# Attention values of layers 2 to 4 formed key rows first and brought into place by transfers through device memory, with a first query group of one tile in layers 2 and 3

## The diff under test

In L = 1 to 3 the value products are made the other way round. `vt` multiplies Wv by the context (one product for each pair of heads, into VT), and `vk` multiplies VT by Wo, for 128 key rows at a time out of all 308, so that a key row holds all heads side by side (VK). `vout` sends the key rows to device memory (`vws`), and `vin` brings them back into VW, each group of 77 keys by itself. The bias is added when VK is written. The value part of `half`, `prod` and `fold`, the `vwt` and the `vwb` are gone. In L = 1 and 2 the query groups are of one, three, four, four and four tiles. The pieces stand in the plan as the diff shows.

```diff
 Q_GROUPS = {0: [(0, 1), (1, 4), (4, 8), (8, 12), (12, 16)],
-            **{L: [(0, 4), (4, 8), (8, 12), (12, 16)] for L in (1, 2, 3)}}
+            **{L: [(0, 1), (1, 4), (4, 8), (8, 12), (12, 16)] for L in (1, 2)},
+            3: [(0, 4), (4, 8), (8, 12), (12, 16)]}
...
 SECOND_LAYER = """
     back.0.0.0 X.0.34 U.0.33 H.0.32 D.0.31 X.0.35 U.0.34 H.0.33 D.0.32 X.0.36 U.0.35 H.0.34 D.0.33 X.0.37 U.0.36
-        H.0.35 D.0.34 X.0.38 U.0.37 H.0.36 D.0.35 U.0.38 H.0.37 D.0.36 H.0.38 D.0.37 D.0.38 half.1.0.0 prod.1.0.0
-        even.1.0.0 half.1.0.1 prod.1.0.1 even.1.0.1 fold.1.0.0 fold.1.0.1 fold.1.0.2 fold.1.0.3 fold.1.0.4
-        fold.1.0.5 fold.1.0.6 fold.1.0.7 fold.1.0.8 comb.0.0.0 comb.0.0.1 ln.q.1.0.0 back.0.0.1 back.0.1.0
-        back.0.1.1 fold.1.0.9 fold.1.0.10 fold.1.0.11 fold.1.0.12 fold.1.0.13 fold.1.0.14 ln.q.1.0.1 ln.q.1.0.2
-        ln.q.1.0.3 ln.q.1.0.4 ln.q.1.0.5 ln.q.1.0.6 fold.1.0.15 vwt.1.0.0 ln.q.1.0.7 comb.0.1.0 vwt.1.0.1 vwt.1.0.2
-        vwb.1.0 vwt.1.1.0 vwt.1.1.1 vwt.1.1.2 vwb.1.1 comb.0.1.1 vwt.1.2.0 vwt.1.2.1 vwt.1.2.2 ln.q.1.1.0 ln.q.1.1.1
-        vwb.1.2 vwt.1.3.0 ln.q.1.1.2 vwt.1.3.1 xt.q.1.0 vwt.1.3.2 E.1.0.0 E.1.0.1
+    H.0.35 D.0.34 X.0.38 U.0.37 H.0.36 D.0.35 U.0.38 H.0.37 D.0.36 H.0.38 D.0.37 D.0.38 vt.1.0 vt.1.1 vt.1.2 vt.1.3
+        vt.1.4 vt.1.5 vt.1.6 vt.1.7 vk.1.0.0 vk.1.0.1 vk.1.1.0 comb.0.0.0 comb.0.0.1
+        back.0.0.1 vout.1.0 back.0.1.0 back.0.1.1 ln.q.1.0.0 ln.q.1.0.1 vk.1.1.1
+    ln.q.1.0.2 ln.q.1.0.3 ln.q.1.0.4 ln.q.1.0.5 ln.q.1.0.6 ln.q.1.0.7 vk.1.2.0 vk.1.2.1 xt.q.1.0 comb.0.1.0 comb.0.1.1
+        ln.q.1.1.0 ln.q.1.1.1 E.1.0.0 ln.q.1.1.2 ln.q.1.1.3 ln.q.1.1.4 ln.q.1.1.5 ln.q.1.1.6 ln.q.1.1.7
+        E.1.0.1 vin.1.0 vout.1.1 vout.1.2 vout.1.3 vout.1.4 vout.1.5 back.0.2.0 back.0.2.1 vin.1.1 vin.1.2 vin.1.3
     S.1.0.0
     S.1.0.1
-    S.1.0.2 E.1.0.2 ln.q.1.1.3
+    S.1.0.2 E.1.0.2 xt.q.1.1
     S.1.1.0
     S.1.1.1 norm.1.0.0
-    S.1.1.2
-    S.1.2.0 load.L2v ln.q.1.1.4 E.1.1.0 E.1.1.1 ln.q.1.1.5 ln.q.1.1.6 ln.q.1.1.7
-    S.1.2.1 E.1.1.2 E.1.2.0 norm.1.0.1 norm.1.1.0 vwb.1.3 load.L2w T.1.0.0 xt.q.1.1 E.1.2.1 T.1.0.1 back.0.2.0
+    S.1.1.2 comb.0.2.0 comb.0.2.1 ln.q.1.2.0 ln.q.1.2.1 ln.q.1.2.2 ln.q.1.2.3
+    S.1.2.0 load.L2v ln.q.1.2.4 E.1.1.0 E.1.1.1 ln.q.1.2.5 ln.q.1.2.6 ln.q.1.2.7
+    S.1.2.1 E.1.1.2 E.1.2.0 norm.1.0.1 norm.1.1.0 load.L2w T.1.0.0 xt.q.1.2 E.1.2.1 T.1.0.1 back.0.3.0
         T.1.0.2
     S.1.2.2 E.1.2.2 norm.1.1.1
...
-    S.1.3.2 E.1.3.0 T.1.1.0 T.1.1.1 E.1.3.1 back.0.2.1 O.1.0 E.1.3.2 norm.1.2.0 norm.1.2.1 T.1.1.2 comb.0.2.0
+    S.1.3.2 E.1.3.0 T.1.1.0 T.1.1.1 E.1.3.1 back.0.3.1 O.1.0 E.1.3.2 norm.1.2.0 norm.1.2.1 T.1.1.2 comb.0.3.0
...
 THIRD_LAYER = """
-    back.1.0.0 half.2.0.0 prod.2.0.0 even.2.0.0 half.2.0.1 prod.2.0.1 even.2.0.1 fold.2.0.0 fold.2.0.1 fold.2.0.2
-        fold.2.0.3 fold.2.0.4 fold.2.0.5 fold.2.0.6 fold.2.0.7 fold.2.0.8 fold.2.0.9 comb.1.0.0 back.1.1.0
-        ln.q.2.0.0 ln.q.2.0.1 fold.2.0.10 fold.2.0.11 fold.2.0.12 fold.2.0.13 ln.q.2.0.2 ln.q.2.0.3 ln.q.2.0.4
-        ln.q.2.0.5 ln.q.2.0.6 ln.q.2.0.7 fold.2.0.14 fold.2.0.15 comb.1.1.0 ln.q.2.1.0 ln.q.2.1.1 vwt.2.0.0
-        vwt.2.0.1 vwt.2.0.2 vwb.2.0 xt.q.2.0 vwt.2.1.0 vwt.2.1.1 vwt.2.1.2 vwb.2.1 vwt.2.2.0 vwt.2.2.1 vwt.2.2.2
-        vwb.2.2 ln.q.2.1.2 vwt.2.3.0 vwt.2.3.1 vwt.2.3.2 vwb.2.3 load.L3v
+    back.1.0.0 back.1.1.0 vt.2.0 vt.2.1 vt.2.2 vt.2.3 vt.2.4 vt.2.5 vt.2.6 vt.2.7 vk.2.0.0 vk.2.0.1 vout.2.0
+    comb.1.0.0 ln.q.2.0.0 ln.q.2.0.1 comb.1.1.0 vk.2.1.0 vk.2.1.1 ln.q.2.0.2 ln.q.2.0.3 ln.q.2.0.4 ln.q.2.0.5
+        ln.q.2.0.6 ln.q.2.0.7
+    ln.q.2.1.0 ln.q.2.1.1 vk.2.2.0 xt.q.2.0 vk.2.2.1 ln.q.2.1.2 ln.q.2.1.3 ln.q.2.1.4 ln.q.2.1.5 ln.q.2.1.6 ln.q.2.1.7
+        back.1.2.0 vin.2.0 vout.2.1 vout.2.2 vout.2.3 vout.2.4 vout.2.5 vin.2.1 vin.2.2 vin.2.3 load.L3v
     S.2.0.0 E.2.0.0
     S.2.0.1 E.2.0.1
-    S.2.0.2 E.2.0.2
-    S.2.1.0 ln.q.2.1.3 E.2.1.0 ln.q.2.1.4
-    S.2.1.1 ln.q.2.1.5 E.2.1.1 ln.q.2.1.6 norm.2.0.0 ln.q.2.1.7
+    S.2.0.2 E.2.0.2 xt.q.2.1
+    S.2.1.0 comb.1.2.0 ln.q.2.2.0 ln.q.2.2.1 ln.q.2.2.2 ln.q.2.2.3 E.2.1.0 ln.q.2.2.4
+    S.2.1.1 ln.q.2.2.5 E.2.1.1 ln.q.2.2.6 norm.2.0.0 ln.q.2.2.7
     S.2.1.2 norm.2.0.1 E.2.1.2
...
-    S.2.3.1 xt.q.2.1 back.1.2.0 T.2.1.0 E.2.3.1 norm.2.2.0
+    S.2.3.1 xt.q.2.2 back.1.3.0 T.2.1.0 E.2.3.1 norm.2.2.0
...
-    S.2.4.1 comb.1.2.0 T.2.2.0 ln.q.2.2.0 E.2.4.1 ln.q.2.2.1 norm.2.3.0 ln.q.2.2.2
+    S.2.4.1 comb.1.3.0 T.2.2.0 ln.q.2.3.0 E.2.4.1 ln.q.2.3.1 norm.2.3.0 ln.q.2.3.2
...
 FOURTH_LAYER = """
-    load.L3b load.L3w ln.q.3.0.5 ln.q.3.0.6 ln.q.3.0.7 half.3.1.0 prod.3.1.0 even.3.1.0 xt.q.3.0 ln.q.3.1.0 ln.q.3.1.1
-        ln.q.3.1.2 fold.3.1.0 fold.3.1.1 fold.3.1.2 fold.3.1.3 ln.q.3.1.3 ln.q.3.1.4 ln.q.3.1.5 ln.q.3.1.6 ln.q.3.1.7
-        fold.3.1.4 fold.3.1.5 fold.3.1.6 fold.3.1.7 half.3.0.0 prod.3.0.0 even.3.0.0 xt.q.3.1 ln.q.3.2.0 ln.q.3.2.1
-        ln.q.3.2.2 fold.3.0.0 fold.3.0.1 fold.3.0.2 fold.3.0.3 ln.q.3.2.3 ln.q.3.2.4 ln.q.3.2.5 ln.q.3.2.6 ln.q.3.2.7
-        fold.3.0.4 fold.3.0.5 fold.3.0.6 fold.3.0.7 vwt.3.0.0 vwt.3.0.1 vwb.3.0 vwt.3.1.0 vwt.3.1.1 vwb.3.1 vwt.3.2.0
-        vwt.3.2.1 vwb.3.2 vwt.3.3.0 vwt.3.3.1 vwb.3.3
+    load.L3b ln.q.3.0.5 ln.q.3.0.6 ln.q.3.0.7 vt.3.0 vt.3.1 vt.3.2 vt.3.3 half.3.1.0 prod.3.1.0 even.3.1.0 vk.3.0.0
+        vk.3.1.0 xt.q.3.0 vk.3.2.0 vout.3.0 fold.3.1.0 fold.3.1.1 fold.3.1.2 fold.3.1.3 ln.q.3.1.0 ln.q.3.1.1
+        ln.q.3.1.2 fold.3.1.4 fold.3.1.5 ln.q.3.1.3 ln.q.3.1.4 ln.q.3.1.5 ln.q.3.1.6 ln.q.3.1.7 fold.3.1.6 fold.3.1.7
+        vin.3.0 vout.3.1 vout.3.2 vout.3.3 vout.3.4 vout.3.5 vin.3.1 vin.3.2 vin.3.3 load.L3w xt.q.3.1 ln.q.3.2.0
+        ln.q.3.2.1 ln.q.3.2.2 ln.q.3.2.3 ln.q.3.2.4 ln.q.3.2.5 ln.q.3.2.6 ln.q.3.2.7
     S.3.0.0 E.3.0.0
...
-    VWT = put("VWT", [P, NB, 16 * KEYS], at=at_s)
+    VT = put("VT", [P, 8, BK], at=at_s + 12 * C0)
...
+    VK = {1: (arena[:, 0:2048], arena[:, 2048:4096], GM.rearrange("p a b -> p (a b)")),
+          2: (moe1[:, 0:2048], moe1[:, 2048:4096], moe2[:, 0:2048]),
+          3: (arena[:, 0:1024], arena[:, 1024:2048], arena[:, 2048:3072])}
...
+    vws = {L: nc.dram_tensor(f"vw_L{L}", [NB, HEADS[L] * KEYS, P], F32, kind="Internal").ap() for L in (1, 2, 3)}
...
+    def vt_on_dve(L, pair):
+        return pair % 2 == 0
+
+    def even_on_dve(L, c, q):
+
+        return q == 0 or c == 0
+
...
-            elif kind == "vwt":
-                L, n, q = at
+                empty[b] = fold_act.at(L, v, h)
+            elif kind == "vt":
+                L, pair = at
                 b = bank_k[piece]
-                pe.wait_ge(*fold_left(L, 0, HEADS[L] - 1))
-                pe.wait_ge(*fold_left(L, 0, 6))
+                pe.wait_ge(*loaded(f"L{L}v"))
                 free(b)
-                t0 = spans(L)[q][0]
-                for t in spans(L)[q]:
-                    m = min(P, HEADS[L] * KEYS - P * t)
-                    w = turn(bank[b][0:m, P * (t - t0):P * (t - t0) + P], VWT[:, n, P * t:P * t + m], ident)
-                w.then_inc(vwt_sum.up(L, n, q), 1)
-                empty[b] = vwt_left(L, n, q)
+                mm(bank[b][:, 0:BK], wv[:, P * pair:P * pair + P], ctxT, start=True,
+                   stop=True).then_inc(vt_sum.up(L, pair), 1)
+                empty[b] = vt_made(L, pair)
+            elif kind == "vk":
+                L, c, q = at
+                two = pair_k[piece]
+                for b in two:
+                    free(b)
+                m = min(P, BK - P * c)
+                for k in range(4):
+                    pe.wait_ge(*vt_made(L, 4 * q + k))
+                    for r in range(2):
+                        w = mm(bank[two[r]][0:m, P * k:P * k + P], VT[64 * r:64 * r + 64, 4 * q + k, P * c:P * c + m],
+                               wo[64 * r:64 * r + 64, 4 * q + k, :], start=True, stop=True)
+                w.then_inc(vk_sum.up(L, c, q), 1)
+                empty[two[0]], empty[two[1]] = vk_even(L, c, q), vk_act.at(L, c, q)
...
+            elif kind == "vt":
+                L, pair = at
+                if vt_on_dve(L, pair):
+                    dve.wait_ge(*vt_sum.at(L, pair))
+                    dve.wait_ge(*att_sum.at(L - 1, NT - 1))
+                    v.tensor_copy(VT[:, pair, :], bank[bank_k[piece]][:, 0:BK]).then_inc(vt_dve.up(L, pair), 1)
+            elif kind == "vk":
+                L, c, q = at
+                if even_on_dve(L, c, q):
+                    m, b = min(P, BK - P * c), bank[pair_k[piece][0]]
+                    dve.wait_ge(*vk_sum.at(L, c, q))
+                    out = VK[L][c].rearrange("p (h d) -> p h d", d=P)[0:m, 8 * q:8 * q + 8:2, :]
+                    if q == 0:
+                        v.tensor_tensor(out[:, 0, :], b[0:m, 0:P], bo[0:m, L, :], ALU.add)
+                    first = int(q == 0)
+                    v.tensor_copy(out[:, first:4, :], b[0:m, P * first:4 * P].rearrange("p (h d) -> p h d", d=P)).then_inc(
+                        vk_dve.up(L, c, q), 1)
...
             elif kind == "comb":
                 L, g, c = at
```

(177 more changed lines are left out.)

64 lines of the change are left out of this document (15 added, 49 removed).

## The program it belongs to

```python
for L in range(4):                       # 16, 16, 16, 8 heads
    h = layernorm(x)
    q, k, v = h @ Wq, ctx @ Wk, ctx @ Wv # split into heads of 8 (L = 0) or 64 columns
    att = softmax(q @ k.T * scale)       # per head, masked in L = 0 and 2, clipped in L = 2
    x = x + concat_heads(att @ v) @ Wo + bo
    x = x + ffn[L](layernorm(x))         # L = 0, 1, 3: routed experts; L = 2: dense
```

## Where the time went without the edit

| | before |
|---|---|
| device time, median of 3 | 790.82 us (789.88 to 791.99) |
| profiled execution, its own time | 793.46 us |
| its span in the trace | 792.2 us |
| PE busy (matmul) | 713.0 us, 90% |
| PE weight loads | 591.0 us, 75% |
| DVE busy | 532.5 us, 67% |
| ACT busy | 493.9 us, 62% |
| POOL busy | 288.2 us, 36% |
| chain that ended last, by engine | PE 65%, DVE 20%, ACT 7%, issue 3%, POOL 2%, DMA 2% |
| transfers | 55.68 MB, 81 GB/s of device memory over the span |

### Profiler output for the unedited kernel

The page is one execution under the profiler, slowest core; times in us unless marked ns, Lnnn a source line. Parts: engine busy times, 40 slices in busy tenths (PEclk is TensorE's granted clock), DMA queues, the critical chain, the costliest instruction groups (busy, mean ns, idle before and its releaser), DMA issues.

```text
span 792.2 us, 16493 instructions
## 1 busy us (share of the span) xinstructions
PE 713.0 (90%) x5129; PEld 591.0 (75%) x5129; DVE 532.5 (67%) x1843; ACT 493.9 (62%) x1614; POOL 288.2 (36%) x331
## 2 busy tenths in 40 slices
...
GB/s 268 288 207 222 241 40 79 42 102 104 63 277 81 1 15 8 18 45 84 38 144 1 1 1 1 1 1 1 0 1 1 1 213 0 1 16 28 56 72 47
DMA packets 35142, 55.68 MB, mean 70 GB/s; under 512 B 7072, under 2 KB 26400, under 8 KB 33136
## 3 DMA queue, kind: packets, MB, share of 16 engines
...
...
## 4 chain that ended last, share of the span: by engine, by line
PE 65%; DVE 20%; ACT 7%; issue 3%; POOL 2%; DMA 2%; SPq 1%; DVEq 0%; ACTq 0%; POOLq 0%
PE bank L1141 11%; PE bank L1103 8%; PE bank L1113 8%; PE bank L1033 7%; PE bank L995 6%; PE bank L1009 4%; PE bank L939 4%; PE bank L984 3%; DVE s_xn L1322 3%; DVE s_total L1377 2%; ACT s_S L1854 2%; PE bank L1150 2%; PE bank L962 2%; PE bank L1093 1%; DVE s_peak L1366 1%
## 5 line engine op out<-in xcount | busy, mean ns | idle before, releaser
L2024 POOL TENSOR_TENSOR s_S<-s_S,s_inv 128x462 f32<-128x462 f32 (+2 forms) x108 | 99.8, 940 | 123.4 <-DVE s_inv L1380 121.9
L995 PE MATMUL bank<-s_A,s_xTq 128*128 128x308 f32 (+1 forms) x256 | 99.6, 493 | 5.2 <-ACT s_S L1872 2.2
L1033 PE MATMUL bank<-s_VW,s_PT 128*128 128x128 f32 (+2 forms) x800 | 98.6, 278 | 4.9 <-DVE s_x L1407 4.8
L1009 PEld LDWEIGHTS bank<-s_ident,s_S 128*128 128x128 f32 x560 | 68.2, 143 | 45.6 <-issue 21.6
L1033 PEld LDWEIGHTS bank<-s_VW,s_PT 128*128 128x128 f32 (+2 forms) x800 | 94.1, 194 | 6.0 <-DVE s_x L1407 5.7
L1886 ACT ACTIVATE s_PT<-bank 128x512 f32<-128x512 f32 (+2 forms) x160 | 85.0, 561 | 19.6 <-PE bank L1009 19.0
L2055 POOL DMA_INDIRECT xs<-s_xn,s_sli x64 | 62.0, 969 | 84.4 <-issue 43.2
L1009 PE MATMUL bank<-s_ident,s_S 128*128 128x128 f32 x560 | 86.2, 277 | 7.2 <-POOL s_S L2024 5.6
L1922 ACT ACTIVATE s_hT<-bank,s_b1T 128x128 f32<-128x128 f32 x184 | 52.4, 371 | 18.6 <-PE bank L1113 16.5
L1854 ACT ACTIVATE s_S<-bank,s_peak 128x77 f32<-128x77 f32 x256 | 59.1, 371 | 5.8 <-DVE s_peak L1343 5.7
L1863 ACT ACTIVATE s_S<-s_S 128x462 f32<-128x462 f32 (+1 forms) x64 | 36.6, 573 | 34.9 <-DVE s_S L1357 29.5
...
...
## 6 DMA issues: line engine op xcount, KB each, us to landing
...
```

Of the source, the lines that this page charges most:

```text
L995: w = mm(bank[j][:, 0:(g1 - g0) * KEYS], xTq_of(L, n)[:, i % 4, :], A[:, n, g0 * KEYS:g1 * KEYS], start=True, stop=True)
L1009: w = turn(bank[b][:, P * (t - t0):P * (t - t0) + P], S[s][:, P * t:P * t + P], ident)
L1033: w = mm(bank[b][:, 0:P], PT[k][0:m, t, :], VW[0:m, n, t, :], start=t == 0, stop=t == nt - 1)
L2024: p.tensor_tensor(val, val, rep(inv[s][:, h0:h1], KEYS, 2), ALU.mult).then_inc(normed.up(L, i, k), 1)
```

## Expected

Until the first scores, PE's own queue and the chain return, comb, layer norm on DVE bound the kernel, afterwards PE; +4 - 5 - 4 = -5 to -6 gave 785.5 us, range 775 to 796.

## Measured

Run time went up by 3.0%.

The changed kernel takes 816.96 us (814.0 to 819.64, ten runs) against 792.53 us for the kernel before, timed beside it; the ratio is 1.030 with a 95% interval of 1.027 to 1.033. It is 24 us slower than the kernel before; 785.5 us had been forecast. The profiled execution took 814.92 us, its span is 813.5 us.

A forecast was written before the change was run, and what follows sets the result against it.

The forecast's parts named there:

- PE work: Value products per layer: 10.2 us in place of 15.2, five us less, half of that in L = 3.
- Layer 2 of the four (L = 1): Attention of L = 1: about 4 us won at the start, last return near 253 holding DVE some 8; net +4 us.
- Layer 3 (L = 2): Attention of L = 2: no such weights in the way, 5 us less, all kept.
- The rate: Transfer queue in L = 1: 8.9 MB at 430 GB/s at best take 21 us or more.
- its way to be slower: L = 1: 512-byte packets at half rate, last return near 270, costing 20 us instead of 8; 797 us; slower 0.19.
- The early first scores: Start of attention in L = 1: one tile in place of four brings the score some 6 us forward, about 4 stay.
- Layer 4 (L = 3): Attention of L = 3: 2.6 us of work on PE and some idle time go, 4 us less.

## Review

### Why the prediction was wrong

**Main cause.** The change puts 2.5 MB of value stores and 2.5 MB of value loads, in pieces of 512 bytes, on the queue on which the rows of the experts of the layer before return (in L = 1 and in L = 2). The returns of three groups of tiles stand behind them. DVE, which takes its work in a fixed order, waits 10.3, 4.1 and 7.4 us for them, and the softmax and PE wait with it. With the returns issued first and nothing else altered the kernel took 795.0 us in place of 817.0; with the stores cut to an eighth and the loads to a sixth, in the order of the change, it took 795.2 us. With four-tile groups the same two orders gave 790.8 and 816.7 us. So the order on the queue is some 22 of the 24 us. How much of this is the waits themselves and how much the half clock that PE has after them was not separated.

The Trainium skill, in "DMA: Bandwidth & Descriptors", section "Queues, rings and completion order", says that transfers issued by SP use one row of rings, one on each transfer engine, and that an engine takes descriptors in ring order. The trace agrees: the return issued at 247.15, behind the value loads and 3.9 MB of weights, landed 11.7 us later, where one before the change, with little ahead of it, landed after 3.1 us.

**PE work: the size right, its worth not.** The forecast had 10.2 us for the new value products of a layer in place of 15.2. The parts that the trace isolates bear it out: eight products in 4.15 us, 48 in 5.73 us (0.12 us each). Such a product uses 64 rows of the array, upper and lower half in turn; a full-height one of the same width takes 0.22 us (20 instructions, two to a product, 2.23 us). The Trainium skill's "TensorEngine Tiling (Array Packing)", section "Key Properties", says that tiles work independently of each other, and by that, two at half height go together; the trace agrees.

But the forecast counted this work in full as time, and it is not. Values by transfers, returns first and four-tile groups as before took 790.8 us, ratio 0.9977 (0.9953 to 1.0002): at most 4 us won where some 12 us of PE work go in three layers. In L = 1 PE then waits 3.9 us for the normalized rows from DVE, so the first scores start 3.1 us earlier (225.8 against 228.8) and the first product with VW 1.8 us earlier (241.4 against 243.2). Even that is gone before the experts, whose first down product comes at 356.3 against 354.9: one group of products with VW near 322 takes 3.9 us in place of 2.5, at a granted clock of 0.67 in place of 1.00 (320 to 324), and PE waits 2.2 us for rows of the experts in place of 0.6. No run isolates these two.

**Layer 2 of the four (L = 1): a failed step, the mechanism named but a return left out.** The forecast saw a return behind stores, loads and weights, landing near 253 us; it landed at 258.9. It put a single stall of 8 us on it and a net of +4 us. It put nothing on the return before it, for tiles 4 to 7, which the five-group plan places behind the first value load and the stores. This one was issued at 234.4, DVE wanted it at 229.3, and its stall is the longest (10.3 us). Measured net: +16.0 us.

**Layer 3 (L = 2): the other failed step.** The forecast said that no such weights stand in the way here and that 5 us less are all kept. The value traffic itself, with 0.5 MB of weights, stands in the way: the return for tiles 8 to 11 was issued at 446.35 and DVE waited 7.4 us for it. Measured over the stretch from the experts of L = 1 into the dense part of L = 2: +7.5 us. With the returns first it was -0.1 us, so even then the 5 us were not kept.

**The rate.** The sum took 430 GB/s "at best", a rate of weight loads. Between 224 and 240 us, with stores of values, the trace has 97 to 217 GB/s, half or less, but with the transfer engines busy for a share of 0.32 to 0.76 only; with value loads in L = 2 it has 283 GB/s at full share. So half the rate, which the forecast named as its way to be slower, holds for the stretch of the stores and not for the pieces as such. That way gave 797 us, with one late return landing near 270. In the run returns came late for three groups, and that one at 258.9.

**The early first scores: an expected gain that is none.** The forecast kept 4 of 6 us in L = 1 for the one-tile group. With the returns first, the scores start at 220.9 us in place of 228.8, but the first product with VW comes at 245.2 against 243.2 before the change. After tile 0, PE waits 4.9 us for the normalized rows of tiles 1 to 3 from DVE and 3.3 us for their transposed copy from ACT, which takes it after the exponentials of tile 0. With four-tile groups (values still by transfers, returns first) the kernel took 790.8 us, ratio 0.9977 (0.9953 to 1.0002), against 795.0 us, ratio 1.0032 (1.0013 to 1.0052), with the one-tile group. That the two waits are what costs the 4 us fits both traces, but no run isolates them.

**Layer 4 (L = 3): -0.2 us measured in place of -4.** The first scores start 13.1 us after the dense part's last product (660.3 to 673.4) in place of 16.4 us (638.9 to 655.3), but PE then waits 3.4 us for the exponentials of the first tiles (1.7 and 0.4 us before), and the next four score products take 3.7 us in place of 2.6, at a granted clock of 0.77 (680 to 684) in place of 1.00. The first product with VW is 25.6 us after the end of the dense part against 26.2. The cause of the longer wait was not tested.

**The clock at the first scores** of L = 1 played no part that shows. With the returns first and PE kept at full clock there by spare products the kernel took 796.2 us, not less than the 795.0 us without them. This does not hold for the clock as a whole: of nineteen executions of the kernel before, timed beside the one with the returns first, the three with a mean granted clock of 0.960 took 796.5 to 796.6 us and the sixteen with 0.964 to 0.966 took 790.2 to 792.7 us. The profiled kernel after had 0.948, the one before 0.964.
